# A decoder of two layers on one core: stream loads by chunks, first loads and fills inside normalisations, three projection chunks in flight

## The edit

The constants for the first normalisation come first, then the stream in four chunks with a semaphore each, then six weights (`EARLY`); the other weights are issued in retention's first stage and waited for in its last, where two are turned. Setup and first normalisation are one stage. In retention three chunks of projections are in flight (banks 0 to 5), head sums use banks 6 and 7, and the decay's last steps come after the first chunk. The first four context pairs and the first transposed half are loaded by SP in the normalisation ahead of context attention; the first two key loads in the one ahead of head attention, where GpSimd and VectorE also make the fills. The value bias goes into the output bias by one small product at the start of head attention, and three chunks of the output projection no longer wait for the last batch.

```diff
-def normalize(g, tag):
+def normalize(g, tag, spare=None, sync=None, gpsimd=None, vector=None):
...
+        if sync:
+            block.sync(sync)
+        if gpsimd:
+            block.gpsimd(gpsimd)
...
         @block.vector
         def _(dve):
+            if vector:
+                vector(dve)
             for c in range(CH):
                 dve.wait_ge(rooted, c + 1)
...
-def setup(g):
+def begin(g):
...
+            sp.dma_start(g.consts[:, first:last], g.d["consts"][:, first:last]).then_inc(means_in, 16)
+            for c in range(CH):
+                sp.dma_start(chunk(g.xt, c), chunk(g.d["xT"], c)).then_inc(x_in[c], 16)
+            for name in EARLY:
                 sp.dma_start(g.w[name][:], g.d[name]).then_inc(g.weights_in, 16)
-            sp.wait_ge(stream_in, 32)
+            sp.dma_start(g.consts[:, 0:first], g.d["consts"][:, 0:first]).then_inc(consts_in, 16)
+            sp.dma_start(g.consts[:, last:], g.d["consts"][:, last:]).then_inc(consts_in, 16)
+            sp.wait_ge(consts_in, 32)
+            sp.wait_ge(g.weights_in, 16 * len(EARLY))
...
+            pe.wait_ge(filled, 4)
+            pe.wait_ge(means_in, 16)
+            for c in range(CH):
+                pe.wait_ge(x_in[c], 16)
...
-def finish_weights(g):
...
 def retention(g):
...
+            @block.sync
+            def _(sp):
+                for name in g.small:
+                    if name not in EARLY:
+                        sp.dma_start(g.w[name][:], g.d[name]).then_inc(g.late_in, 16)
...
                 def project(c):
-                    if c >= 2:
-                        pe.wait_ge(scaled, c - 1)
-                    bank = 4 * (c % 2)
+                    if c >= 3:
+                        pe.wait_ge(scaled, c - 2)
+                    bank = 2 * (c % 3)
...
-                        mm = nc.tensor.matmul(g.bank(2 + 4 * (c % 2) + k)[:, 0:CW], c_["head_sum"], chunk(sq[:, k, :], c), start=True, stop=True)
+                        mm = nc.tensor.matmul(g.bank(6 + k)[:, 0:CW], c_["head_sum"], chunk(sq[:, k, :], c), start=True, stop=True)
                     mm.then_inc(summed, 1)
-                    if 1 <= c < CH - 1:
-                        project(c + 1)
+                    if c < CH - 2:
+                        project(c + 2)
...
 def context_attention(g):
...
+        def first_loads(sp):
+            load(sp, 0, 0)
+            sp.dma_start(cd[0][:], g.d["ctxT"][0].rearrange("p (n s) -> p n s", n=3)).then_inc(straight[0], 16)
+            for p in range(1, 4):
+                load(sp, p, p)
+
+        normalize(g, "n2", spare=(qq[:, 0, :], qq[:, 1, :]), sync=first_loads)
...
 def head_attention(g):
...
+        def first_loads(sp):
+            for p in range(2):
+                load(sp, p, p)
+
+        def fill(pool):
+            nc.gpsimd.memset(k3[0][96:128].bitcast(F32), 1.0).then_inc(filled, 1)
+            for u in range(2):
+                nc.gpsimd.memset(q3[u][96:128].bitcast(F32), 0.0).then_inc(filled, 1)
+            pool.wait_ge(filled, 3)
+
+        def fill_rest(dve):
+            for u in range(2):
+                nc.vector.memset(vs[u][:, :, :, DH:V9], 1.0).then_inc(filled_rest, 1)
+            nc.vector.memset(k3[1][96:128].bitcast(F32), 1.0).then_inc(filled_rest, 1)
+            dve.wait_ge(filled_rest, 3)
+
+        normalize(g, "n5", spare=(ot[:, 0, :], ot[:, 1, :]), sync=first_loads, gpsimd=fill, vector=fill_rest)
...
+                for n in range(2):
+                    mm = nc.tensor.matmul(g.bank(PK)[:, 0:1], g.w[f"HWo{n}"][:], g.w["Hbv2"][:, n:n + 1], start=(n == 0), stop=(n == 1))
+                mm.then_inc(bias_out, 1)
...
-                pe.wait_ge(biased, CH)
-                for c in range(CH):
+                for c in range(CH):
+                    if c == CH - 1:
+                        normed.wait(pe, B - 1)
...
-                v.memset(g.bank(PV), 0.0).then_inc(filled, 1)
-                for u in range(2):
-                    v.memset(q3[u][96:128].bitcast(F32), 0.0).then_inc(filled, 1)
-                    v.memset(vs[u][:, :, :, DH:V9], 1.0).then_inc(filled, 1)
-                    v.memset(k3[u][96:128].bitcast(F32), 1.0).then_inc(filled, 1)
...
-                for c in range(CH):
-                    for n in range(2):
-                        t = v.tensor_scalar(chunk(ot[:, n, :], c), chunk(ot[:, n, :], c), g.w["Hbv2"][:, n:n + 1], None, ALU.add)
-                    t.then_inc(biased, 1)
...
+EARLY = ("Wq", "Wk", "Wa", "A_log", "dt_bias", "Wv")
```

More of the change, by code:

```diff
@@ L181, in normalize @@
         sem = lambda n: g.semaphore(f"{tag}_{n}")
-        sq = ctx.enter_context(nc.sbuf_tensor(f"{tag}_sq", [128, NT], F32))
-        sd = ctx.enter_context(nc.sbuf_tensor(f"{tag}_sd", [128, NT], F32))
+        sq, sd = spare or (ctx.enter_context(nc.sbuf_tensor(f"{tag}_{n}", [128, NT], F32))[:] for n in ("sq", "sd"))
         centred, squared, var_done, logged, rooted, normed = (
@@ L222, in _ @@
             dve.wait_ge(normed, CH)
-def setup(g):
+def begin(g):
     nc = g.nc
     with ExitStack() as ctx:
-        stream_in, filled = g.semaphore("stream_in"), g.semaphore("filled")
-        g.weights_in = g.semaphore("weights_in")
+        sem = lambda n: g.semaphore(f"n1_{n}")
+        sb = lambda n: ctx.enter_context(nc.sbuf_tensor(f"n1_{n}", [128, NT], F32))
+        sq, sd = sb("sq"), sb("sd")
+        means_in, consts_in, filled = sem("means_in"), sem("consts_in"), sem("filled")
+        x_in = [sem(f"x_in{c}") for c in range(CH)]
+        g.weights_in, g.late_in = g.semaphore("weights_in"), g.semaphore("late_in")
+        centred, squared, var_done, logged, rooted, normed = (
+            sem(n) for n in ("centred", "squared", "var", "logged", "rooted", "normed"))
+        first, last = g.at["mean"][0], g.at["centre"][0] + 128
         block = ctx.enter_context(nc.Block())
@@ L234, in _, with variance, square @@
         def _(sp):
-            sp.dma_start(g.consts[:], g.d["consts"]).then_inc(stream_in, 16)
-            sp.dma_start(g.xt[:], g.d["xT"]).then_inc(stream_in, 16)
-            for name in g.small:
+            sp.dma_start(g.consts[:, first:last], g.d["consts"][:, first:last]).then_inc(means_in, 16)
+            for c in range(CH):
+                sp.dma_start(chunk(g.xt, c), chunk(g.d["xT"], c)).then_inc(x_in[c], 16)
+            for name in EARLY:
                 sp.dma_start(g.w[name][:], g.d[name]).then_inc(g.weights_in, 16)
-            sp.wait_ge(stream_in, 32)
+            sp.dma_start(g.consts[:, 0:first], g.d["consts"][:, 0:first]).then_inc(consts_in, 16)
+            sp.dma_start(g.consts[:, last:], g.d["consts"][:, last:]).then_inc(consts_in, 16)
+            sp.wait_ge(consts_in, 32)
+            sp.wait_ge(g.weights_in, 16 * len(EARLY))
+        @block.tensor
+        def _(pe):
+            def variance(c):
+                pe.wait_ge(squared, c + 1)
+                nc.tensor.matmul(g.bank(4 + c)[:, 0:CW], g.c["mean"], chunk(sq, c), start=True, stop=True).then_inc(var_done, 1)
+            pe.wait_ge(filled, 4)
+            pe.wait_ge(means_in, 16)
+            for c in range(CH):
+                pe.wait_ge(x_in[c], 16)
+                nc.tensor.matmul(g.bank(c)[:, 0:CW], g.c["centre"], chunk(g.xt, c), start=True, stop=True).then_inc(centred, 1)
+                if c >= 1:
+                    variance(c - 1)
+            variance(CH - 1)
+        @block.scalar
+        def _(act):
+            nc.scalar.preload_act_table_set(LN_EXP)
+            def square(c):
+                act.wait_ge(centred, c + 1)
+                nc.scalar.activation(chunk(sq, c), g.bank(c)[:, 0:CW], ACT.Square).then_inc(squared, 1)
+            square(0)
+            act.wait_ge(filled, 4)
+            for c in range(CH):
+                if c + 1 < CH:
+                    square(c + 1)
+                act.wait_ge(var_done, c + 1)
+                nc.scalar.activation(chunk(sd, c), g.bank(4 + c)[:, 0:CW], ACT.Ln, bias=g.eps_ln[:, 0:1]).then_inc(logged, 1)
+                act.wait_ge(logged, c + 1)
+                nc.scalar.activation(chunk(sd, c), chunk(sd, c), ACT.Exp, scale=-0.5).then_inc(rooted, 1)
         @block.vector
@@ L247, in _ @@
             nc.vector.memset(g.ps[:], 0.0).then_inc(filled, 1)
-            dve.wait_ge(filled, 4)
-def finish_weights(g):
[L253 to L269, removed]
+            for c in range(CH):
+                dve.wait_ge(rooted, c + 1)
+                nc.vector.tensor_tensor(chunk(g.xn, c), g.bank(c)[:, 0:CW], chunk(sd, c), ALU.mult).then_inc(normed, 1)
+            dve.wait_ge(normed, CH)
 def retention(g):
@@ L312, in _ @@
                     pe.wait_ge(squared, c + 1)
[L313 removed]
+                    if c == 0:
                         pe.wait_ge(v_step, 1)
[L315 to L316 removed]
+                    if c >= 1:
+                        pe.wait_ge(limited, c)
                     for k in range(2):
[L318 removed]
```

(62 more changed lines are left out.)

17 lines of the change are left out of this document (5 added, 12 removed).

## The program it belongs to

```python
# x: (32, 56, 128), ctx_1024: (32, 1500, 128); six blocks, each added to the stream
x = x + retention(_layernorm(x), ...)            # 16 heads, gated, decay per head
x = x + context_attention(_layernorm(x), ctx_1024, ...)   # one head of 128
x = x + experts(_layernorm(x), ...)              # 8 experts, top 2, relu
x = x + causal_attention(_layernorm(x), ...)     # 16 heads, rotary
x = x + head_attention(_layernorm(x), ctx_1024, ...)      # 16 heads over ctx, biases, output bias bo
x = x + experts2(_layernorm(x), ...)             # 8 experts + a shared one, silu

def _layernorm(x, axis=-1, eps=1e-05):
    m = jnp.mean(x, axis=axis, keepdims=True)
    v = jnp.var(x, axis=axis, keepdims=True)
    return (x - m) / jnp.sqrt(v + eps)

# retention: q, k = _l2norm((x @ Wq).reshape(..., h, d)), same for k
# head_attention's end:
ctx = einsum('bhqk,bhkd->bhqd', softmax(q k / sqrt(8)), v)   # v = key @ Wv.T + bv
return ctx @ Wo.T + bo
```

## The kernel as it stood

| What | us |
|---|---|
| median of three runs | 1786.2 |
| profiled execution / its span | 1782.38 / 1780.6 |
| PE, DVE, ACT, POOL busy | 1577.3, 1188.4, 878.1, 650.9 |
| first matmul of the first normalisation | 17.73 |
| retention projections: first matmul, last chunk scaled | 30.05, 62.5 |
| context attention: first load issued, first matmul on it, last sums begun | 153.81, 166.10, 323.1 |
| context attention: row maxima of a pair begun: 2nd, 3rd, 13th, 14th, 15th, 16th pair | 186.42, 195.28, 284.10, 294.09, 304.61, 313.48 |
| head attention: loads issued, first query matmul | 750.79, 751.21 |
| head attention: last normalised sums, next normalisation | 1524.89, 1539.64 |

### Profiler output for the unedited kernel

How to read it: one execution, slowest core, us unless ns; L and a number is a source line. 1 busy time by engine, 2 the same in 40 slices (tenths; PEclk the granted TensorE clock), 3 DMA queues, 4 the chain that set the end, 5 groups by cost and what they waited for, 6 DMA issues and landing times. The chain is left out here.

```text
span 1780.6 us, 45113 instructions
## 1 busy us (share of the span) xinstructions
PE 1577.3 (89%) x16380; PEld 1198.3 (67%) x16380; DVE 1188.4 (67%) x1873; ACT 878.1 (49%) x1337; POOL 650.9 (37%) x714
## 2 busy tenths in 40 slices
PE   5795999599999877649999999999999999759998
PEld 2442666389899655337777777777777777448887
DVE  2542455467878567387777777777777776259998
ACT  2453233222222335426666766666676666324444
POOL 0210000258787425133333333333333331138886
PEclk8997999899999888789999999999999999869999
DMA  2005997022120000066555555555555554022211
GB/s 70 2 0 133 258 256 186 18 78 78 39 77 21 1 2 2 35 136 140 136 138 138 138 138 138 136 125 131 131 130 131 130 129 97 13 67 66 65 65 41
DMA packets 52318, 169.76 MB, mean 95 GB/s; under 512 B 12513, under 2 KB 23649, under 8 KB 52242
## 3 DMA queue, kind: packets, MB, share of 16 engines
q1 hardware_dynamic: 49938, 156.45, 35.0%
q10 hardware_dynamic: 2304, 12.29, 2.5%
HBM read 91.18 MB, written 1.04 MB: 52 GB/s over the span
## 5 line engine op out<-in xcount | busy, mean ns | idle before, releaser
L1646 DVE TENSOR_REDUCE hat_tops<-banks 128x1 f32<-128x500 f32 x672 | 448.1, 678 | 132.7 <-PE banks L1440 132.4
L1547 ACT ACTIVATE hat_pb<-banks 125x896 f32<-125x896 f32 x384 | 331.3, 916 | 145.4 <-PE banks L1459 144.2
L1440 PE MATMUL banks<-hat_kh,hat_qm 128*128 128x500 f32 x672 | 311.7, 465 | 19.0 <-DVE hat_tops L1646 17.4
L1592 POOL TENSOR_TENSOR hat_kl<-hat_kf,hat_kh 128x500 fp32r<-128x500 f32 x96 | 121.4, 1265 | 484.7 <-DMA hat_k<-hat_kh 297.6
L1459 PEld LDWEIGHTS banks<-hat_q,hat_k 128*125 128x125 f32 x1536 | 218.6, 188 | 39.3 <-issue 24.3
L1459 PE MATMUL banks<-hat_q,hat_k 128*125 128x224 f32 x1536 | 235.9, 276 | 5.3 <-issue 4.3
L1450 PE MATMUL banks<-hat_pb,hat_vs 125*27 125x168 f32 (+1 forms) x6144 | 186.2, 262 | 0.1
L1450 PEld LDWEIGHTS banks<-hat_pb,hat_vs 125*27 125x27 f32 (+1 forms) x6144 | 135.6, 98 | 72.9 <-ACT hat_pb L1547 39.0
L1440 PEld LDWEIGHTS banks<-hat_kh,hat_qm 128*128 128x128 f32 x672 | 128.2, 191 | 63.7 <-DVE hat_tops L1646 45.2
L1075 ACT ACTIVATE ffn_rg<-banks 128x448 f32<-128x448 f32 x128 | 69.9, 546 | 169.6 <-PE banks L1034 169.6
L1753 POOL CAST moe_hh<-moe_hf 128x448 fp32r<-128x448 f32 x144 | 117.3, 834 | 62.5 <-ACT moe_hf L1812 62.5
(11 more groups left out here) (266 smaller groups left out, 2908.7 us busy)
## 6 DMA issues: line engine op xcount, KB each, us to landing
hat_k<-hat_kh SPq DMA_DIRECT2D x256, 187.5 KB, 4.8
hat_ct<-ctxT SPq DMA_DIRECT2D x32, 750.0 KB, 6.1
hat_k<-hat_kl SPq DMA_DIRECT2D x128, 187.5 KB, 4.5
ctx_cx<-ctx SPq DMA_DIRECT2D x32, 672.0 KB
ctx_cd<-ctxT ACTq DMA_DIRECT2D x16, 750.0 KB, 6.8
moe_cb<-all_expert_weights SPq DMA_DIRECT2D x9, 896.0 KB, 4.7
ffn_cb<-all_expert_weights SPq DMA_DIRECT2D x8, 896.0 KB, 4.8
moe_raw<-Mw SPq DMA_DIRECT2D x18, 256.0 KB, 4.8
```

Source lines behind the costliest of these rows:

```text
L1440: peak_out.inc(nc.tensor.matmul(g.bank(PK + m % 2)[:, 0:SB], qm[u][:].rearrange("p h i -> p (h i)")[:, r * 128:r * 128 + 128], kh[u][:, c ...
L1547: exped.inc(nc.scalar.activation(pb[t % 4][:].rearrange("p (n i) -> p n i", n=2), g.ps[0:SW, 2 * (t % 2):2 * (t % 2) + 2, 0:2 * QW], ACT.E ...
L1592: k_low.inc(nc.gpsimd.tensor_tensor(kl[:, cols], kf[:, cols], kh[u][:, cols].bitcast(F32), ALU.subtract))
L1646: peaked.inc(v.tensor_reduce(tops[:, r, n:n + 1], g.bank(PK + m % 2)[:, 0:SB], AX_X, ALU.max))
```

## On the chip

The edit saved 3.0% of the run time.

The changed kernel takes 1734.16 us, the median of four runs (1733.57 to 1736.03), against 1788.59 us for the kernel before in the same comparison (1779.74 to 1793.97): a ratio of 0.9702 with a 95% interval of 0.966 to 0.9744. The profiled execution took 1733.57 us with a span of 1731.8 us, 48.8 us under the span before. The kernel before spreads over 14 us from run to run, so a single profile of it is good to a few microseconds only.

A forecast was written before the change was run, and what follows sets the result against it. The prediction took the path to run through stages divided by all-engine barriers, so every touched stage is exposed. Terms of 13 + 5 + 16 + 10 + 6 = 50 us off 1786.2 gave 1736 us, 8 in 10 between 1724 and 1750.

The forecast's parts named there:

- The start: Kernel's opening up to retention: with six weights ahead of the barrier, retention starts near 16.5 us, not 30.0; 13 us less.
- Retention projections: Retention's projections, 30 to 62.5 us: three chunks in flight and the decay off the tail give 5 us.
- Context attention: Context attention: loads issued 17 us earlier save 12 us of waiting and 4 us of stretched first pairs, 16 us.
- The step on the clock: Context attention's first pairs: PE goes on at 154.4 us with its clock up, and their 4 us of stretching goes.
- The step on the late loss: Late in context attention: loads fall behind by 2.8 us, and this loss remains since demand and supply stay.
- Head attention's opening: Head attention's first reductions: without fills they start near 764, not 777.8 us, but keys come near 782; 10 of 14 us.
- GpSimd's fill: In the normalisation: GpSimd's fill estimated at 6 us from 0.52 us for 544 columns, and hidden there.
- Output projection: Head attention's end: bias additions of 3 us go and three chunks start at 1524, not 1528.25 us; 6 us less.
- The strongest objection: Head attention's 32 batches of 22.7 us: a shifted phase between DMA and reductions adds 1.7 us each, giving 1791 us.

## Afterwards

### Why the prediction held in sum and where its steps missed

The kernel is a row of stages with a barrier over all engines between them, so what shortens a stage's opening or end shortens the whole. That is the main cause of the gain, 54 us by medians (1788.6 to 1734.2 us) and 48.8 us by the profiled spans: work and waits that depended on nothing in their stage were taken off its opening or its end. In the profiles retention begins 13.6 us earlier, context attention is 15.1 us shorter, head attention 15.6 and retention 3.4; the untouched rest changed by 1.2 us. Put back one at a time, the start cost 16.5 us by medians, the context loads 17.8, the output projection 7.5, the fills 6.9, the retention projections 6.6 and the key loads nothing. These medians come from three comparisons, in which the kernel before itself took 1782.8 to 1788.6 us. Their sum is 54 us; with each kernel set against the kernel before in its own comparison it is 68 us. So the medians show which parts matter, and the sizes are better read from the stages in the traces. The forecast was 50 us less, 1736 us, from terms of 13, 5, 16, 10 and 6 us.

**The start, 13 us forecast, 13.6 measured.** The first matmul moved from 17.73 to 5.33 us, where the fill of PSUM ends, and retention's from 30.05 to 16.45. With the old start alone in the new kernel retention began at 30.04 us again.

**Retention projections, 5 us forecast, 3.4 in the profile and 6.6 by the medians.** The term was right on average and treated as one number where it is a range: three chunks in flight took 25.0 to 31.0 us in six profiles of the same instructions, two chunks 32.5 and 33.4. The changed kernel's own profile had a slow case, 29.7 us, with a granted clock of 0.50 between 20 and 24 us where another, 25.0 us, had 1.00. This agrees with the Trainium skill, page "TensorE: Matmul & The Clock Gate", section "What's actually happening", which says that the same kernel can show a different number of slow matmuls from one run to the next. With two chunks put back the kernel took 1740.7 us, but only 2.5 us of that lie in retention when its profile is held against the changed kernel's, so the 6.6 us are no measure of the term. The forecast's two parts, the third chunk and the decay, were never put back apart.

**Context attention, 16 us forecast, 15.1 measured, from other parts.** The forecast took 12 us from the wait for the first data, 4 us from the stretched first pairs, "with its clock up", and let a late loss of 2.8 us stand. Up to the pairs' first matmul the profile shows 11.4 us less. The step on the clock failed. A wait of 1.99 us for the second transposed half went, but with the data in hand PE still ran most of its first two pairs at a granted clock of 0.50, though its idle waits there were only 1.95 us: the first two maxima stood 11.5 us apart (13.1 before, 8.87 in the steady part), and from the first matmul to the third maximum the gain was 1.0 us, not 4. The step on the late loss failed too: it was gone in this profile, which gave 2.8 us. It is not a property of the schedule that the change leaves alone. A pair's loads are 2.3 MB by their shapes, so a pair every 8.87 us asks for some 260 GB/s (an estimate); four profiles without a lag moved 261 GB/s at a DMA share of 0.91 to 0.95, and in the 20 us ahead of each lag the engines were busy all the time and moved 227 to 248 GB/s. The shortage falls at one pair or another: 4.9 us lost with the old start alone put back and 4.95 us with only the key loads put back, both with early context loads, 6.7 us with late ones, none after the second pair in four other profiles. Why the engines moved less in those stretches stays open. With late context loads the kernel took 1752.0 us; its stage is 17.0 us longer in the profile, of which the opening is 10.2 and the lag 6.7. The two misses cancelled, by luck: with a lag of 5 us the term would have been 10 us. Whether early loads also make the shortage rarer was not settled.

**Head attention's opening, 10 us forecast, about 9 measured.** Two fills of 5.06 us and smaller ones stood ahead of the first row maxima. Counted from the query projection, the maxima begin 14.5 us earlier without them, the first scores 12.1 us, since they now wait 3.5 us for the copies of keys between buffers, and the first batch's sums 10.0 us, since PE comes out of that wait at a granted clock of 0.50 (four matmuls took 1.15 us together, 0.67 with no wait). With the fills alone put back these were 14.2, 11.9 and 9.8 us, and the kernel took 1741.1 us. The forecast had the copies as the limit and placed them 3 us too early; the clock behind the wait, 2 us, it did not have. Ahead of the query projection 1.1 us were lost, which the forecast put at nothing: the small product with the value bias takes 0.85 us of PE there, and the fills in the normalisation are hidden but for 0.25 us. That these errors and this loss came out within 1 us of the forecast is in part luck. It did not price the key loads at all, and they are worth nothing: with them put back the kernel took 1733.0 us and each distance in the opening was the same to 0.1 us. GpSimd's fill was estimated at 6 us and took 5.09.

**Output projection, 6 us forecast, 6.8 to 7.5 measured.** From the last sums' matmul to the next normalisation it took 16.3 us before and 9.1 after. With the additions and the wait back, that was 15.9 us and the kernel took 1741.6 us; the 16 matmuls took 8.63 us in place of 6.24, after an idle 4.28 us.

**The strongest objection** was that head attention's 32 batches would each become slower in the shifted phase. Between the first and the last batch's sums lie 700.5 us before and 701.0 after, so it did not come.

**Not forecast at all:** causal attention, whose instructions the change leaves as they were, was 2.2 us shorter in the profile. In the six kernels with one part put back it took 131.6 to 134.6 us, against 134.3 before and 132.1 after, so it is counted as chance.

### What to carry to other kernels

With barriers between stages, price a change by stage: find what releases the first instruction of the expensive engine and what the last one waits for, and move loads, fills and constant terms that depend on nothing into the stage before. Follow each saving to the next limit (here the key copies took 2.4 of 14.5 us, and the clock after that wait took 2.1 more), and price what the move itself puts on the path (here a product of 0.85 us). Where a load moves to a place at which its consumer was not waiting for it, as with the keys here, expect nothing; and where DMA supply and PE's demand agree within some per cent, do not count a lag in a single profile as a property of the kernel.

### What the runs showed of the hardware

- Fills of 5.06 us on VectorE and 5.09 us on GpSimd ran at the same time (708.68 to 711.64 us), and VectorE's took no longer than it did alone before, 5.06 us. No run has GpSimd's fill alone. For VectorE this agrees with the Trainium skill, page "SBUF — State Buffer", section "Who interferes with whom", by which a VectorE instruction with at most one SBUF input, outside the modes that use two ports, does not contend with GpSimd.
- In the kernel before, PE had the first context pair 12.3 us after its first issue, with the transposed half issued from ScalarE's queue beside it; that half landed after 10.9 us, ahead of the pair. With only the context loads put back, all issued from one queue in the order of need, PE had the pair after 9.7 us and the transposed half landed after 12.0. That is two profiles and no run of its own. It fits the Trainium skill, page "DMA: Bandwidth & Descriptors", section "Issuing engines are not separate DMA queues", which says that transfers run on the same 16 engines and interleave whichever engine started them.
- With late context loads, a DMA wait of 3.9 us cost 6.7 us of the pair's distance. The granted clock was 0.50 from 196 to 200 us, behind the wait, and the 8 and 48 matmuls there took 1.93 and 4.72 us, against 1.07 and 2.83 us at the full clock.
- The lower clock came with shorter idle waits too: in context attention of the changed kernel PE stood idle twice for 1.95 us, until 137.77 and 149.48 us, and the granted clock was 0.50 from about 138.8 to 145.8 us and from 149 to 155.6 us, with PE busy nearly all of that time.
- The same instructions in the same stage took 25.0 to 31.0 us from one profile to another. Differences of 5 us between single profiles of this kernel mean little.
